# Fixed memsets between gathers, and another order of attention's steps on three engines

### What is the reference?

```python
h = relu(layernorm(x))
q, k, v = h @ Wq.T, h @ Wk.T, h @ Wv.T            # (N, 8 heads, 16)
scores = einsum('ehc,ehc->eh', q[dst], k[src]) / sqrt(16) + edge_attr @ We.T
ex = exp(scores - segment_max(scores, dst)[dst])
x = x + segment_sum(v[src] * ex / segment_sum(ex, dst)[dst], dst)
h = relu(layernorm(x))
for W, b, gamma, beta in layers:                   # three of them
    msg = (h @ W)[src] * (dinv[src] * dinv[dst])   # edges and self loops
    h = batch_norm(relu_but_last(segment_sum(msg, dst) + b), gamma, beta)
x = x + h
```

### What was edited?

Two things are changed. First, the waits that set when each gather is issued are removed, in attention and in the aggregation. In their place GpSimd writes zeros to 448 columns of eight partitions of a scratch tile after every gather, on two buffers in turn, and a gather waits until the memset before the last one is done. Second, in attention the step lists of VectorE, TensorE and ScalarE have another order; the bias product is computed one round earlier (lag 1 in place of 2) and waits for the addition of the previous block's bias; `fall_short` and `gain_exp` move to the next round, so the maxima `ml` have two buffers; `spread_scale` waits for `nodes_made` and `count_copied`, and its result and those of `put_nodes` lie at other places of PSUM, the first now in another bank.

```diff
@@ -611,7 +612,8 @@
         qk = tile("qk", [P, C * HEADS])
         sc = tile("sc", [P, SLOTS, C * HEADS])
         sct = tile("sct", [P, 2, P])
-        ml = tile("ml", [P, HEADS])
+        ml = tile("ml", [P, 2, HEADS])
+        rest = tile("rest", [HEADS, 2, REST])
         md = tile("md", [P, C, HEADS])
         above = tile("above", [P, C * HEADS])
         below = tile("below", [P, C * HEADS])
@@ -633,10 +635,10 @@
         ps_node, ps_scale, ps_turn, ps_max = (psum("ps_" + s) for s in ("node", "scale", "turn", "max"))
         node_ps, near_ps = ps_node[:, 0:MSG], ps_max[:, 0:64].rearrange("p (h c) -> p h c", h=HEADS)
         mt_ps, back_ps, mbt_ps = ps_max[:, 64:72], ps_max[:, 72:80], ps_max[0:HEADS, 128:256]
-        sf_ps = ps_scale[:, 0:128]
+        sf_ps = ps_node[:, 144:272]
         me_ps, bias_ps = ps_scale[:, 384:448], ps_scale[:, 448:512]
         hot_ps, place_ps, sct_ps = ps_turn[:, 0:128], ps_turn[:, 128:256], ps_turn[:, 256:384]
-        num_ps, den_ps = ps_node[:, 256:384], ps_node[AUXD:AUXROWS, 384:512]
+        num_ps, den_ps = ps_node[:, 272:400], ps_node[AUXD:AUXROWS, 0:128]
 
         made, we_in, tables, moved = (sem(s) for s in ("made", "we_in", "tables", "moved"))
         idx_in = [sem(f"idx_in{k}") for k in range(SLOTS)]
@@ -717,34 +720,18 @@
             with passes(pool, sh, env) as w:
                 pool.wait_ge(tables, w + 1)
 
-                def pace(s, ch):
-                    if ch == 0:
-                        s.freed(pool, bc_read[0], 3)
-                    if ch == 1:
-                        s.freed(pool, md_made, 3)
-                    if ch == 2:
-                        s.freed(pool, prod_made, 2)
-                    if ch == 3:
-                        s.freed(pool, near_read, 3)
-                    if ch == 4:
-                        s.freed(pool, qk_made, 2)
-                    if ch == 5:
-                        s.freed(pool, m_kept, 3)
-                    if ch == 6 and not (isinstance(s.n, int) and s.n < 4):
-                        pool.wait_ge(added, 2 * (s.nth - 4))
-                    if ch == 7:
-                        s.freed(pool, msg_made, 3)
-
                 def gather(s):
                     pool.wait_ge(idx_in[s.slot], 16 * s.use)
                     s.freed(pool, msg_made, SLOTS)
                     for ch in range(C):
-                        pace(s, ch)
+                        if not (isinstance(s.n, int) and s.n * C + ch < 2):
+                            pool.wait_ge(rested, C * s.nth - (C + 1 - ch))
                         alone(pool)
                         nc.gpsimd.indirect_dma_start(
                             kv[:, s.slot, ch, :], None, env["kv_tab"],
                             bass.IndirectOffsetOnAxis(ap=idx[:, s.slot, ch:ch + 1], axis=0)
                         ).then_inc(kv_in[s.slot][ch], 16)
+                        nc.gpsimd.memset(rest[:, ch % 2, :], 0.0).then_inc(rested, 1)
 
                 steps(pool, sh.BLOCKS, SLOTS, [(0, gather)], w)
 
@@ -790,13 +777,14 @@
                 def add_bias(s):
                     dve.wait_ge(qk_made, s.nth)
                     dve.wait_ge(bias_made, s.nth)
+                    s.freed(dve, m_spread, 1)
                     nc.vector.tensor_tensor(sc[:, s.slot, :], qk[:, :], bias_ps, ALU.add).then_inc(sc_made, 1)
 
                 def run_max(j):
                     def run(s):
                         dve.wait_ge(bc_made[j], s.nth)
-                        s.freed(dve, short_made, 1)
-                        nc.vector.tensor_reduce(ml[:, HALF * j:HALF * (j + 1)],
+                        s.freed(dve, short_made, 2)
+                        nc.vector.tensor_reduce(ml[:, s.slot % 2, HALF * j:HALF * (j + 1)],
                                                 ps_bc[j][:, :].rearrange("p (h e) -> p h e", e=P), AX.X, ALU.max
                                                 ).then_inc(bc_read[j], 1)
                     return run
@@ -805,7 +793,7 @@
                     for j in range(2):
                         dve.wait_ge(bc_read[j], s.nth)
                     s.freed(dve, near_made, 1)
-                    nc.vector.tensor_tensor(md[:, :, :], ml[:, :].unsqueeze(1).to_broadcast([P, C, HEADS]),
+                    nc.vector.tensor_tensor(md[:, :, :], ml[:, s.slot % 2, :].unsqueeze(1).to_broadcast([P, C, HEADS]),
                                             env["mask_c"][:, :].unsqueeze(2).to_broadcast([P, C, HEADS]), ALU.mult
                                             ).then_inc(md_made, 1)
 
@@ -854,7 +842,7 @@
                 def fall_short(s):
                     dve.wait_ge(m_back, s.nth)
                     s.freed(dve, less_made, 1)
-                    nc.vector.tensor_tensor(short[:, :], back_ps, ml[:, :], ALU.subtract).then_inc(short_made, 1)
+                    nc.vector.tensor_tensor(short[:, :], back_ps, ml[:, s.slot % 2, :], ALU.subtract).then_inc(short_made, 1)
 
                 def scale_nodes(s):
                     k = s.slot % 2
@@ -867,7 +855,7 @@
                                             ).then_inc(nodes_made, 1)
 
                 def shrink(s):
-                    dve.wait_ge(scale_spread, s.nth)
+                    dve.wait_ge(placed, s.nth)
                     dve.wait_ge(den_scale_made, s.nth)
                     if not (isinstance(s.n, int) and s.n < 1):
                         dve.wait_ge(added, 2 * (s.nth - 1))
@@ -885,10 +873,9 @@
                     nc.vector.tensor_tensor(den, den, den_ps, ALU.add).then_inc(added, 1)
 
                 steps(dve, sh.BLOCKS, SLOTS, [
-                    (3, run_max(0)), (3, run_max(1)), (3, own_max), (2, products), (3, above_score),
-                    (4, scale_nodes), (4, load_bases), (3, node_max), (2, add_up), (3, load_first), (4, shrink),
-                    (3, raise_max), (2, add_bias), (4, merge), (0, place_one), (0, hot_one),
-                    (3, messages), (3, fall_short)], w)
+                    (2, products), (3, run_max(0)), (3, run_max(1)), (3, own_max), (4, fall_short), (2, add_up),
+                    (2, add_bias), (4, load_bases), (0, hot_one), (3, above_score), (4, scale_nodes), (3, node_max),
+                    (3, messages), (4, shrink), (4, merge), (0, place_one), (3, load_first), (3, raise_max)], w)
                 dve.wait_ge(added, 2 * (w + 1) * sh.BLOCKS)
                 next_pass(nc, dve, sh, env, (turn, wrap, by, step), (moved, tables), w)
 
@@ -915,7 +902,8 @@
 
                 def spread_scale(s):
                     pe.wait_ge(scale_made, s.nth)
-                    pe.wait_ge(above_made, s.nth if isinstance(s.n, int) and s.n == sh.BLOCKS - 1 else s.nth + 1)
+                    pe.wait_ge(nodes_made, s.nth)
+                    pe.wait_ge(count_copied, s.nth)
                     nc.tensor.matmul(sf_ps, sel_feat[:, :, :].rearrange("h d e -> h (d e)"), scale[:, :], start=True,
                                      stop=True).then_inc(scale_spread, 1)
 
@@ -1017,18 +1005,17 @@
                 def bias(s):
                     k = s.slot
                     pe.wait_ge(attr_in[k], 16 * s.use)
-                    s.freed(pe, above_made, 1)
-                    if not (isinstance(s.n, int) and s.n < 2):
-                        pe.wait_ge(scaled, 2 * (s.nth - 2))
+                    s.freed(pe, sc_made, 1)
+                    s.freed(pe, above_made, 2)
                     for j in range(J):
                         last = nc.tensor.matmul(bias_ps[:, j * 32:(j + 1) * 32], att[:, k, j, :], we[:, :],
                                                 start=True, stop=True)
                     last.then_inc(bias_made, 1)
 
                 steps(pe, sh.BLOCKS, SLOTS, [
-                    (2, mask(0)), (2, mask(1)), (3, spread_max), (3, near_max), (4, spread_scale), (4, put_nodes),
-                    (3, turn_near), (1, spread_q), (2, bias), (3, turn_max), (2, turn_scores), (3, give_back),
-                    (2, spread_scores), (0, turn_hot), (0, turn_place), (3, sum_up)], w)
+                    (2, mask(0)), (2, mask(1)), (3, spread_max), (3, near_max), (2, turn_scores), (1, spread_q),
+                    (4, spread_scale), (4, put_nodes), (3, turn_near), (2, spread_scores), (1, bias), (3, sum_up),
+                    (0, turn_hot), (0, turn_place), (3, turn_max), (3, give_back)], w)
 
         @block.scalar
         def _(act):
@@ -1106,8 +1093,8 @@
                     nc.scalar.activation(place_t[:, s.slot, :], place_ps, ACT.Copy).then_inc(place_copied, 1)
 
                 steps(act, sh.BLOCKS, SLOTS, [
-                    (3, exp), (4, copy_count), (3, scale_exp), (3, copy_max), (2, copy_scores), (0, cast_place),
-                    (3, gain_exp), (0, copy_hot), (0, copy_place), (0, widen_hot)], w)
+                    (4, gain_exp), (2, copy_scores), (3, exp), (4, copy_count), (0, widen_hot), (0, cast_place),
+                    (0, copy_hot), (0, copy_place), (3, copy_max), (3, scale_exp)], w)
 
 
 def normalise(nc, sh, env):
```

(13 more changed lines are left out.)

### What does the profiler show before the change?

The page is one execution under the profiler, slowest core; times in us unless marked ns, Lnnn a source line. Parts: engine busy times, 40 slices in busy tenths (PEclk is TensorE's granted clock), DMA queues, the critical chain, the costliest instruction groups (busy, mean ns, idle before and its releaser), DMA issues. The chain is left out here.

```text
span 5762.4 us, 159851 instructions
## 1 busy us (share of the span) xinstructions
PE 5032.3 (87%) x49582; PEld 3422.7 (59%) x49582; DVE 4398.2 (76%) x13500; ACT 2287.1 (40%) x5686; POOL 3133.2 (54%) x3144
## 2 busy tenths in 40 slices
PE   3688999989999889747997899998899996899995
PEld 1355555555555555526775677774577774577773
DVE  7577777777777777788997788885688886788886
ACT  3433333333333333333443344445544444444442
POOL 2477777777777777560000555551555553555551
PEclk9766666676666676557776999999999998999997
DMA  4544444444344444343333433343433335533335
GB/s 130 159 122 118 116 113 117 116 118 118 113 114 116 118 120 115 89 141 100 92 91 105 135 117 117 117 117 102 141 117 117 118 117 130 160 117 117 117 117 164
DMA packets 541998, 688.37 MB, mean 119 GB/s; under 512 B 217072, under 2 KB 427905, under 8 KB 541722
## 3 DMA queue, kind: packets, MB, share of 16 engines
q0 software_dynamic: 140208, 338.71, 20.9%
q1 hardware_dynamic: 401692, 348.45, 20.0%
HBM read 619.25 MB, written 67.52 MB: 119 GB/s over the span
## 5 line engine op out<-in xcount | busy, mean ns | idle before, releaser
L744 POOL DMA_INDIRECT at_kv<-kv_tab,at_idx x1568 | 1605.3, 1024 | 551.5 <-issue 375.2
L2254 ACT ACTIVATE ag_msg<-ag_pair 128x768 bf16<-128x768 f32 x1200 | 940.2, 809 | 1307.3 <-PE ag_pair L2184 1303.2
L2193 PE MATMUL ag_sum<-ag_hot,ag_msg 128*128 128x240 bf16 x10800 | 1266.0, 267 | 1.4 <-DVE ag_msg L2123 1.4
L2193 PEld LDWEIGHTS ag_sum<-ag_hot,ag_msg 128*128 128x128 bf16 x10800 | 983.5, 98 | 332.7 <-issue 286.5
L2068 POOL DMA_INDIRECT ag_spill<-g_tab,ag_idx x600 | 580.6, 968 | 1087.9 <-DMA ag_idx<-spill_tab 578.4
L2075 POOL DMA_INDIRECT ag_spill<-g_tab,ag_idx x750 | 711.5, 949 | 350.5 <-PE ag_pair L2184 203.6
L2106 DVE TENSOR_SCALAR ag_hot<-iota_win,ag_node 128x240 bf16<-128x240 bf16 x4350 | 900.4, 294 | 0.0
L2184 PE MATMUL ag_pair<-xs,ag_pick 128*32 128x384 bf16 x14400 | 755.6, 330 | 63.0 <-DVE ag_pick L2096 62.4
L2123 DVE CAST ag_msg<-ag_pair 128x768 bf16<-128x768 f32 x600 | 572.3, 954 | 169.1 <-PE ag_pair L2184 161.2
L2184 PEld LDWEIGHTS ag_pair<-xs,ag_pick 128*32 128x32 bf16 x14400 | 302.4, 96 | 320.8 <-issue 149.7
L2096 DVE TENSOR_SCALAR ag_pick<-ag_pick,iota_p 128x1024 bf16<-128x1024 bf16 x450 | 216.7, 482 | 254.6 <-DMA ag_pick<-slot_tab 254.6
(11 more groups left out here) (330 smaller groups left out, 8155.5 us busy)
## 6 DMA issues: line engine op xcount, KB each, us to landing
ag_pick<-slot_tab SPq DMA_DIRECT2D x150, 768.0 KB
rk_hi_bc<-hi_tab SPq DMA_DIRECT2D x50, 896.0 KB
at_attr<-attr SPq DMA_DIRECT2D x196, 128.0 KB
at_qd<-q_tab SPq DMA_DIRECT2D x1568, 12.0 KB
at_kv<-kv_tab,at_idx POOLq DMA_INDIRECT x1568
ag_spill<-g_tab,ag_idx POOLq DMA_INDIRECT x1350
tr_dv<-dinv_tab SPq DMA_DIRECT2D x72, 256.0 KB
g_tab<-xs SPq DMA_DIRECT2D x48, 384.0 KB
```

The costliest lines, as they stand in the source:

```text
L744: nc.gpsimd.indirect_dma_start(kv[:, s.slot, ch, :], None, env["kv_tab"], bass.IndirectOffsetOnAxis(ap=idx[:, s.slot, ch:ch + 1], axis=0)) ...
L2193: last = nc.tensor.matmul(sum_ps[k][:, 0:WIN], row[:, part * DIM:(part + 1) * DIM], hot[:, k, ch, :], start=first and part == 0, stop=end ...
L2254: nc.scalar.activation(msg[:, p % 4, :, :], pair_ps[p % 3][:, :, 0:3 * DIM], ACT.Copy).then_inc(copied[p], 1)
```

### What were the times without the change?

| | before |
|---|---|
| time, median of 3 | 5,733.8 us |
| the profiled execution's time | 5,764.23 us |
| its span in the profile | 5,762.4 us |
| PE busy | 5,032.3 us (87%) |
| VectorE (DVE) busy | 4,398.2 us (76%) |
| ScalarE (ACT) busy | 2,287.1 us (40%) |
| GpSimd (POOL) busy | 3,133.2 us (54%) |
| granted TensorE clock, 75 to 2,240 us | 0.68 |
| granted TensorE clock, 3,680 to 4,620 us | 0.98 |

### What did the forecast say?

GpSimd was taken as nearly the bound in attention; memsets lengthen its round by 1.1 us, 215 us over 196 rounds, with nothing lost in the aggregation: 5,734 + 215 = about 5,950 us, range 5,620 to 6,400 us.

### Did it help?

New time over old: 1.082, so slower.

The changed kernel takes 6,217.4 us (median of 8 runs, 6,215.98 to 6,221.75) against 5,750.6 us for the kernel before in the same comparison: a ratio of 1.082, interval 1.0799 to 1.0836, so 467 us slower. The forecast was 5,950 us, with 6,400 us as its upper end.

A forecast was written before the change was run, and what follows sets the result against it.

The forecast's parts named there:

- GpSimd as nearly full: In attention, GpSimd was said to be nearly the bound itself: unpaced gathers need 10.84 us of a round of 11.03 us.
- 0.46 us for a memset of 448 columns: On GpSimd behind each gather, a memset of 448 columns should take 0.46 us, since 512 columns took 0.530 us.
- the gap hidden by the memset: On GpSimd, the memset hides the 0.30 us of issue before a gather: period 1.41 us, attention round 12.1 us.
- The forecast's own dearer case: Memset on top of the issue time: period 1.71 us, round 14.5 us, span 15.4 us, kernel 6,550 us; held less likely.
- the meeting with VectorE: In attention, a gather meeting VectorE's 1.22 us message product takes 1.79 us, not 0.95 us: 0.84 us counted per round.
- 215 us for attention: In attention, the memsets make each round 1.1 us longer, 215 us over 196 rounds.
- nothing lost in the aggregation: In the aggregation, nine gathers need 12.7 us of a span repeating after 14.48 us, so the memsets cost nothing.
- the new order as a gain too small to matter: In attention, GpSimd's limit leaves the new order at most 0.2 us of 11.03 us a round, 37 us over 196 rounds.
- VectorE's 1.08 us and 0.85 us of waits: In attention, VectorE's waits a round for bias product and spread scores, into which the new order puts other work.
- GpSimd's 10.84 us: GpSimd's unpaced round of gathers in attention, 8 x 1.25 + 0.84 us, said to stay whatever other engines gain.

### Why the prediction named the side and missed the size

**Main cause: the memsets fill GpSimd.** The changed kernel is 467 us slower because GpSimd writes 0.46 us of zeros after every gather and has no time for it. A gather, its memset and the gap between take 1.62 us, so eight take 13.0 us, where a round of attention (one block of edges, 196 in all) had taken 10.98 us; in the trace of the changed kernel this engine waits for no other. With the memsets put in alone, in place of the paced waits and with every step list as before, the kernel took 6,215.6 us, within the noise the changed kernel's 6,217.4 us. Attention's gathers stretch over 386 us more and those of the three aggregations over 70 us more, which is the 456 us between the two spans.

**Right: which engine, and that the memset is priced by its length.** The forecast named GpSimd as nearly full, 0.46 us for a memset of 448 columns, and a slower kernel by way of this engine. The memset took 0.462 us. With memsets of 128 columns at the same places, 0.194 us each, GpSimd had slack again, and the kernel took 5,996.9 us.

**Wrong: the gap hidden by the memset.** The sum took it that a memset hides the whole 0.30 us gap ahead of a gather, which gave 1.41 us from one gather to the next. 0.16 us of the gap stood, so two undisturbed gathers start 1.57 us apart (0.95 + 0.46 + 0.16). The forecast's own dearer case, 1.71 us, was as far off: the memset hides about half of the gap. At eight gathers this term was 1.3 us a round short, the largest error of the sum.

**Wrong, in the other direction: the meeting with VectorE.** 0.84 us a round was counted for a gather held by the message product. In the changed kernel gathers average 0.988 us against 0.95 us undisturbed, about 0.3 us a round, as the memset runs beside the product and takes part of that time. With the period of 1.57 us and 0.84 us the round would have been 13.4 us; measured from GpSimd's rows it is 13.0 us. In place of 215 us for attention, 386 us were lost.

**Wrong: nothing lost in the aggregation.** The forecast set nine gathers, 9 x 1.41 = 12.7 us, against the 14.48 us after which the work on a span repeats. That left out the 0.16 us of gap and took gather and memset at their undisturbed lengths. In the changed kernel nine gathers took 14.9 us (memsets of 0.51 us on average and gathers of 0.98 us), and 70 us were lost over the three convolutions.

**Wrong, and hidden: the new order as a gain too small to matter.** The forecast took VectorE's 1.08 us and 0.85 us of waits for what the order gives back, with GpSimd's 10.84 us as the only limit, so that at most 37 us could be won and nothing lost. That was no floor: where the granted clock was 0.81 the kernel before already did rounds of 10.2 us. The order alone, with the gathers paced as before and no memsets, took 5,999.8 us, 4.2% more than before, a round of 12.16 us. The two costs do not add: GpSimd's 13.0 us cover TensorE's 12.2 us. So taking the memsets out of the changed kernel brought it only to 5,995.1 us. VectorE's two waits did go, but others took their place: its listed waits over 400 to 2,200 us grew from 2.4 to 3.3 us a round. TensorE's queue now asks for ScalarE's copy of the maxima 0.91 us before it is there, and its work grew from 9.9 to 11.2 us a round as the granted clock over the same stretch went from 0.67 to 0.54. Without memsets and paced waits a round took 12.04 us; with the transpose and copy of the maxima moved ahead of the one-hot ones it took 11.49 us and the kernel 5,887.3 us. So about half of the order's 1.06 us a round came from this wait.

**Open: the other half.** It goes together with the clock, whose two levels are 1.2 and 2.4 GHz, but the clock is not shown to be its cause. The 36 stretches of 50 us between 400 and 2,200 us, with 21 instructions of VectorE to a round, give the round at each granted clock. In the kernel before it is 10.4 us where the clock was 0.71 to 0.81 (seven stretches) and 11.4 us at 0.57 to 0.60 (six). In the changed kernel without memsets it is 11.8 us at 0.57 to 0.59 (15 stretches) and 12.2 us at 0.50 to 0.51 (nine), and the clock never goes higher. With the maxima moved ahead it is 11.5 us at 0.57 and at 0.50. So at one low clock the two orders lie 0.4 us apart, and 0.1 us with the maxima moved. What sets them apart besides is that the kernel before spends 30 of its 36 stretches above 0.60. One stretch at the high end and one at the low end, before:

```profile
1250.00:1300.00 50.00, 43.25 (x327) 26.65 (x327) 40.31 (x103) 19.36 (x79) 38.41 (x39) 0.81 0.44 123
1500.00:1550.00 50.00, 46.30 (x280) 29.36 (x280) 34.91 (x93) 17.27 (x68) 36.58 (x37) 0.58 0.40 113
```

And in the changed kernel without memsets:

```profile
900.00:950.00 50.00, 45.06 (x272) 27.95 (x270) 35.61 (x91) 16.96 (x73) 31.93 (x34) 0.59 0.39 111
1200.00:1250.00 50.00, 46.46 (x267) 29.58 (x267) 33.86 (x86) 14.97 (x64) 30.61 (x33) 0.50 0.38 104
```

The fifth number pair is GpSimd's, the third VectorE's; the clock is third from the end. These stretches do not show that the clock sets the round, and not the round the clock. Two runs point different ways. Three products with unread results added to TensorE made the kernel 0.5% faster with the clock at 0.58 in place of 0.54. But with the maxima moved ahead the round was the same at 0.50 as at 0.57. That the 0.91 us wait brought the low level is refuted, since without the wait the clock was 0.53. A rival that no run tested is VectorE's new wait of 1.4 us a round for the node products, which comes from `shrink` waiting for `placed`; it is there in all these kernels of the new order. What keeps the new order at the low level was not found. Nor was the old order run without either memsets or paced waits.

### What carries over to other kernels?

Before an instruction is put on an engine as a spacer, add up that engine's round. GpSimd's busy time and gaps already came to 96% of it here (1.03 + 0.30 us a gather, eight in 11.03 us), so the added work lengthened every round, and only about half of each gap was hidden behind it. Take two changes made together apart in both directions: here the first to be removed from the pair gave back 222 us and left the kernel 4.3% above the one before, as the new order's own cost stood right behind the first. When waits are moved off an engine, ask which queue then asks first for what; here two waits vanished from VectorE and the round still grew, in part since TensorE's next item stood behind four copies on ScalarE.

### What did the runs show of the hardware?

- A memset and a gather behave unlike each other beside VectorE's product with two inputs in SBUF. In the kernel before, the gather that met the 1.22 us product took 1.79 us in place of 0.95 us; in the changed kernel the memset that met it took its usual 0.46 us. The Trainium skill, page "GPSIMD Engine Reference", section "Key points", says that GpSimd shares its SBUF interfaces with VectorE and is in contention with instructions of two SBUF inputs. The gather agrees with it, and the memset beside this product does not show it. A memset is not free of such delays, though: beside VectorE's bf16 comparisons in the aggregation one took 0.61 us.
- The gap before a gather is 0.30 us behind another gather and 0.16 us behind a memset, in attention and in the aggregation.
- In attention, without memsets and with the maxima moved ahead, TensorE was busy 96.6% of the time by the profile at a granted clock of 0.53, mostly the 1.2 GHz level. The changed kernel from 3,800 to 6,218 us, mostly the aggregations, was busy 90.6% at a granted clock of 0.96, mostly the 2.4 GHz level. The Trainium skill, page "TensorE: Matmul & The Clock Gate", section "What's actually happening", says that the clock follows how busy TensorE has recently been. The profile's busy share, in which the ends of matmuls are modelled, did not tell the level here: the stretch with the larger share had the lower clock.
